# Self-attention with queries on rows: row sums and block transposes on VectorE in place of products with ones

## Chip, core and metric

One core of a Trainium2 chip runs the whole kernel. The metric is the device time of one execution, in microseconds. The kernel before took 2422.79 us (median of three runs, 2421.78 to 2422.91).

## What is computed

A layer of three parts over x (128 sequences of 32 tokens, 512 features): cross-attention to a context of 257 tokens, causal self-attention within each sequence of 32 tokens, and a linear feed-forward with one of eight matrices. The change lies in the self-attention:

```python
qkv = jnp.einsum('btd,ed->bte', x, Wqkv)
qkv = qkv.reshape(b, t, 3, H, DK).transpose(2, 0, 3, 1, 4)      # H = 16 heads of DK = 32
scores = jnp.einsum('bhtd,bhsd->bhts', q, k) * SCALE
scores = jnp.clip(scores, -10.0, 10.0)
scores = scores + mask[None, None, :, :]                        # causal
attn = jax.nn.softmax(scores, axis=-1)
out = jnp.einsum('bhts,bhsd->bhtd', attn, v)
return jnp.einsum('btd,ed->bte', out, Wout)
```

## The kernel before

The program has three phases. Phase A makes the queries of the cross-attention, phase B the cross-attention itself, and phase C, from about 1825 us on, the self-attention and the feed-forward. Only phase C (`phase_c`) is touched.

**Tiling.** The 4096 tokens are taken in 8 supertiles of 512 (`step(s)`, s = 0..7), each of 4 tiles of 128 tokens (t = 0..3); a tile holds 4 sequences (b) of 32. Features are 4 chunks (g) of 128, a chunk 4 heads (j) of 32. Each engine runs its own `step`, written out by hand; semaphores join them. Step s also finishes the feed-forward of supertile s - 1 (`feed`, `ffn_add`) and starts the transposes of s + 1 (`turn2`); step 0 has no feed-forward (`prev=False`), and step 7 no successor (`more=False`). After step 7 the last feed-forward runs in two halves.

**TensorE.** Full products are made of three f32r passes over high and low parts (`product3`, L73). `block(n)` makes the projections: n = 0..3 the queries, 4..7 the keys, both with features on partitions, and 8..11 the values, with tokens on partitions. `scores(t)` (L1516) then makes, for every g and b, a product with a 128x32 block of keys as stationary operand and a 128x128 moving block of `qb`, where the queries of four heads stand on a block diagonal of zeros; the result has the 32 keys of a sequence on partitions and (head, query) along the row. `values(t)` has for every g four products with v (L1531, into bank OT) and four with a matrix of ones (L1536, into bank DEN), which leave in DEN the softmax sum of each query, copied to 32 partitions. Each of these products is 128x32 by 128x128 in f32, on one strip of 32 columns of the array, and is recorded as two matmuls. Order of a step: nine blocks with the transposes of the previous step after blocks 3 to 6; then `scores(0)`, `feed(0)`, `block(9)`, `scores(1)`, `values(0)`, `feed(1)`, `block(10)`, `scores(2)`, `values(1)`, `feed(2)`, `block(11)`, `scores(3)`, `values(2)`, `feed(3)`, `turn2(0)`, `out(0)`, `values(3)`, and `turn2` and `out` of 1 to 3 in turn.

**ScalarE.** `evac(n)` takes a projection out of PSUM: for the queries four copies of 32 partitions onto the block diagonal (L1261), otherwise one copy (L1264, L1266). `exps(t)` is Exp (L1286). `spreads(t)` copies three of the four strips of `ex` to the block diagonal `pr` (L1144), with the keys on partitions. `o_out(t)` copies OT to `ot` (L1279); `o_high(t)` writes its high part (L1274).

**VectorE.** `mask(t)` clips and masks `ex` (L1381), `spread_last(t)` copies the fourth strip (L1144), `divide(t - 1)` is a reciprocal of all of DEN (L1377), `ffn_add` (L1370) and `out_add` (L1394) add into `res`; `low` (L1363) and the layer norms (L85 to L111) are the rest.

**GpSimd.** For each tile `ot` times `rden` (L1232) and the low part of the result (L1225); beside that the bias of the feed-forward (L1214) and the memset of `xn3`, which serves as second `pr` buffer (L1222).

The normalised result goes to the product with Wout: `out(t)` waits for `o_lo`.

## Time and profile before

| | before |
|---|---|
| median of three runs | 2422.79 us |
| profiled execution: its time | 2422.8 us |
| profiled execution: span | 2421.1 us |
| TensorE busy | 2371.5 us, 98% |
| weight loads busy | 2144.1 us, 89% |
| VectorE busy | 1520.6 us, 63% |
| ScalarE busy | 1340.7 us, 55% |
| GpSimd busy | 721.3 us, 30% |
| mean granted TensorE clock | 0.991 |

In the rows, PE is TensorE (PEld its weight loads), DVE VectorE, ACT ScalarE and POOL GpSimd; L with a number is a line of the kernel. Shares of busy time are means over three phases with different work, so a stage has to be read from its own window. Matmuls are pipelined: a matmul's recorded duration is longer than its distance to the next, and the distance is what the stream costs.

### The profile page before, as it was taken

What the parts mean: (1) busy time and instruction counts of PE and PEld (TensorE: products, weight loads), DVE (VectorE), ACT (ScalarE), POOL (GpSimd) and SP (SyncE); (2) the same over time, 40 slices, a digit from 0 to 9 for tenths busy, and PEclk for the clock granted to TensorE, in tenths of its full rate; (3) what the DMA queues carried; (4) which work ended last, traced back from release to release, by engine and by line L of the source; (5) the groups of instructions that cost most, each with busy time, mean ns of one, the idle gap of its engine ahead of it and who ended that gap; (6) DMA issues with size and microseconds to landing.
All of it is one profiled execution on the core that took longest, in us unless ns stands there. A gap on an engine that the chain in (4) does not pass through costs nothing. (4 is left out here: it accounts for less than half of the span.)

```text
span 2421.1 us, 78251 instructions
## 1 busy us (share of the span) xinstructions
PE 2371.5 (98%) x30240; PEld 2144.1 (89%) x30240; DVE 1520.6 (63%) x4410; ACT 1340.7 (55%) x3106; POOL 721.3 (30%) x555
## 2 busy tenths in 40 slices
PE   6999999999999999999999999999988999999998
PEld 5889999999999999999999999999976888888886
DVE  7756665666666666666666666666655666555546
ACT  3456665666665656655656656556645444444442
POOL 0034234324324323323323323423412222222222
PEclk9999999999999999999999999999998999999999
DMA  5432112112112112112112222211222011111101
GB/s 179 156 96 79 64 58 77 63 56 78 63 56 74 64 60 78 61 59 74 61 63 65 70 63 63 71 63 56 78 68 97 28 44 53 52 35 43 43 24 47
DMA packets 80785, 162.44 MB, mean 67 GB/s; under 512 B 10196, under 2 KB 26580, under 8 KB 80724
## 3 DMA queue, kind: packets, MB, share of 16 engines
q1 hardware_dynamic: 80724, 161.59, 20.4%
q8 instruction: 43, 0.70, 0.1%
q14 instruction: 18, 0.15, 0.0%
HBM read 136.39 MB, written 25.17 MB: 67 GB/s over the span
## 5 line engine op out<-in xcount | busy, mean ns | idle before, releaser
L175 POOL TENSOR_TENSOR split_lo<-raw,split_hi 128x512 fp32r<-128x512 f32 x256 | 336.3, 1333 | 1206.6 <-DVE raw L159 1181.2
L681 ACT ACTIVATE b_sm<-b_sm,b_rinv 128x256 f32<-128x256 f32 x512 | 219.0, 500 | 204.2 <-DVE b_rinv L761 204.2
L673 ACT ACTIVATE b_sm<-b_sm,b_low 128x257 f32<-128x257 f32 x512 | 254.9, 500 | 135.5 <-DVE b_low L747 135.4
L747 DVE CUSTOM_DVE_ANT_0 b_sm<-b_ps,b_mask 128x257 f32<-128x257 f32 x512 | 189.8, 421 | 185.9 <-issue 185.9
L957 PE MATMUL b_ps<-split_hi,wk_hi 128*128 128x256 f32 x1024 | 291.9, 285 | 3.1 <-DVE b_kt L900 3.1
L957 PE MATMUL b_ps<-wv_hi,split_hi 128*128 128x256 f32 x1024 | 292.8, 286 | 0.0
L957 PE MATMUL b_ps<-wv_lo,split_hi 128*128 128x256 f32 x1024 | 287.6, 281 | 0.0
L957 PE MATMUL b_ps<-wv_hi,split_lo 128*128 128x256 f32 x1024 | 287.0, 280 | 0.0
L957 PE MATMUL b_ps<-split_hi,wk_lo 128*128 128x256 f32 x1024 | 287.0, 280 | 0.0
L957 PE MATMUL b_ps<-split_lo,wk_hi 128*128 128x256 f32 x1024 | 286.5, 280 | 0.0
L691 ACT COPY b_pt<-b_ps 128x512 f32<-128x512 f32 x256 | 137.9, 591 | 248.6 <-PE b_ps L1001 248.6
L175 POOL TENSOR_TENSOR split_lo_rest<-sums,split_hi_rest 128x512 fp32r<-128x512 f32 x192 | 242.7, 1294 | 0.0
L957 PE MATMUL b_ps<-split_hi_rest,wk_hi_rest 128*128 128x256 f32 x768 | 224.4, 292 | 0.0
L957 PE MATMUL b_ps<-wv_hi_rest,split_hi_rest 128*128 128x256 f32 x768 | 223.5, 291 | 0.0
L957 PE MATMUL b_ps<-split_lo_rest,wk_hi_rest 128*128 128x256 f32 x768 | 217.7, 283 | 0.0
L957 PE MATMUL b_ps<-split_hi_rest,wk_lo_rest 128*128 128x256 f32 x768 | 217.5, 283 | 0.0
L957 PE MATMUL b_ps<-wv_hi_rest,split_lo_rest 128*128 128x256 f32 x768 | 217.0, 282 | 0.0
L957 PE MATMUL b_ps<-wv_lo_rest,split_hi_rest 128*128 128x256 f32 x768 | 216.9, 282 | 0.0
L792 DVE TENSOR_TENSOR v<-b_ps,b_u 128x512 f32<-128x512 f32 x128 | 88.5, 692 | 202.7 <-PE b_ps L957 202.7
L957 PEld LDWEIGHTS b_ps<-split_hi,wk_hi 128*128 128x128 f32 x1024 | 193.3, 189 | 3.6 <-DVE b_kt L900 3.6
L957 PEld LDWEIGHTS b_ps<-wv_hi,split_hi 128*128 128x128 f32 x1024 | 193.1, 189 | 1.5
L957 PEld LDWEIGHTS b_ps<-wv_lo,split_hi 128*128 128x128 f32 x1024 | 193.0, 188 | 1.4
(205 smaller groups left out, 6335.5 us busy)
## 6 DMA issues: line engine op xcount, KB each, us to landing
raw<-ctx_dram SPq DMA_DIRECT2D x128, 514.0 KB, 4.1
b_mask_raw<-mask_dram SPq DMA_DIRECT2D x256, 64.2 KB, 1.9
a_x<-x_dram SPq DMA_DIRECT2D x8, 1024.0 KB, 5.4
b_qt<-q_scratch SPq DMA_DIRECT2D x64, 128.0 KB, 2.1
b_x<-x_dram SPq DMA_DIRECT2D x32, 256.0 KB, 4.4
x_scratch<-b_x SPq DMA_DIRECT2D x32, 256.0 KB, 2.1
raw<-x_scratch SPq DMA_DIRECT2D x8, 1024.0 KB, 5.5
raw<-x_scratch SPq DMA_DIRECT2D x32, 256.0 KB, 2.6
```

What stands on the lines that cost most here:

```text
L175: pool.tensor_tensor(w["x_lo"][par][i], w["x_sum"][i], w["x_hi"][par][i].bitcast(F32), ALU.subtract).then_inc(w["x_lo_done"], 1)
L673: act.activation(sm[:, h, g, :], sm[:, h, g, :], ACT.Exp, bias=low[:, h, g:g + 1], scale=-1.0, accum_out=rsum[:, h, g:g + 1]).then_inc(exp ...
L681: i = act.activation(sm[:, h, g, 0:NK], sm[:, h, g, 0:NK], ACT.Copy, scale=rinv[:, h, g:g + 1])
L691: act.copy(pt[:, h, kc, :], ps[:, PT[kc], :]).then_inc(pt_evac, 1)
L747: dve.tensor_tensor_reduce(sm[:, h, g, :], ps[:, SC[g], 0:KEYS], mask[:, h, :], -1.0, FAR, ALU.add, ALU.min, low[:, h, g:g + 1]).then_inc( ...
L792: last = dve.tensor_tensor(out, bank(i), other[:], ALU.add)
L957: last = pe.matmul(bank(i)[:, a, :], one[:, d, rows], two[:, d, :], start=(n < 4 and (a, d, k) == (0, 0, 0)), stop=((a, d, k) == (1, 1, 2) ...
```

## The change

Scores are made with the queries on partitions: the keys go to the block diagonal (`kb`, the four-part copy now at n = 4..7), and the queries, scaled, to a plain tile `q`. So Exp's result has the query on the partition and (head, key) along the row. VectorE clips and masks it, sums each head's 32 keys along the row, inverts the 16 sums of a partition, and multiplies; then four 32x512 block transposes, one per sequence, put the normalised probabilities with keys on partitions into the diagonal blocks of `pr`. The products with ones, their bank and the copies of `spreads` and `o_out` are gone, and so are GpSimd's two operations per tile: `o_high` on ScalarE and `o_low`, now on VectorE, read the values' bank. That bank is doubled, `ex` too. GpSimd makes its constants after the stores of the previous phase, and one operation of them goes.

```diff
-        PROJ, TRN, SC, OT, DEN = (0, 1), (2, 3), (4, 5), 6, 7
+        PROJ, TRN, SC, OT = (0, 1), (2, 3), (4, 5), (6, 7)
...
+            pool.wait_ge(w["x2_stored"], 16 * QUADS)
             pool.memset(causal[:], E_HIGH).then_inc(consts, 1)
...
-                for t in range(TILES):
-                    pool.wait_ge(den_done, s * 4 + (t + 1))
-                    pool.wait_ge(o_raw, s * 4 + (t + 1))
-                    o = ot[:, t % 2].rearrange("p c q -> p (c q)")
-                    pool.tensor_tensor(o, o, rden[:, t % 2], ALU.mult).then_inc(o_done, 1)
-                    o_low(t)
...
                     if n < 4:
+
                         if n == 0:
-                            wait(act, pv_mm, s * 16)
+                            wait(act, pv_mm, s * 4)
+                        i = act.activation(q[:, n, :], bank, ACT.Copy, scale=SCALE)
+                    elif n < 8:
                         if not prev:
-                            act.wait_ge(zeroed, n + 1)
+                            act.wait_ge(zeroed, n - 3)
                         for j in range(HG):
                             r = slice(j * DK, (j + 1) * DK)
-                            i = act.activation(qb[r, n, :, j * S:(j + 1) * S],
-                                               bank[r].rearrange("p (u q) -> p u q", q=S), ACT.Copy, scale=SCALE)
-                    elif n < 8:
-                        i = act.copy(k[:, n - 4, :], bank)
+                            i = act.copy(kb[r, n - 4, :, j * S:(j + 1) * S],
+                                         bank[r].rearrange("p (u q) -> p u q", q=S))
...
                 def o_high(t):
-                    act.wait_ge(o_done, s * 4 + (t + 1))
+                    act.wait_ge(pv_mm, s * 4 + (t + 1))
...
-                    wait(act, pr_dve, s * 4 + t)
-                    wait(act, pr_act, s * 12 + 3 * t)
-                    act.activation(ex[:].rearrange("p h q -> p (h q)"), ps[:, SC[t % 2], :],
+                    wait(act, turned, s * 4 + (t - 1))
+                    act.activation(ex[:, t % 2].rearrange("p h q -> p (h q)"), ps[:, SC[t % 2], :],
                                    ACT.Exp).then_inc(exp_done, 1)
...
-                def mask(t):
+                def probabilities(t):
+
+                    e, d = ex[:, t % 2], den[:, t % 2]
                     dve.wait_ge(exp_done, s * 4 + (t + 1))
-                    dve.scalar_tensor_tensor(ex[:], ex[:], E_LOW, seen[:].unsqueeze(1).to_broadcast([P, H, S]),
+                    dve.scalar_tensor_tensor(e, e, E_LOW, seen[:].unsqueeze(1).to_broadcast([P, H, S]),
                                              ALU.max, ALU.min).then_inc(clipped, 1)
-
-                def spread_last(t):
+                    dve.wait_ge(clipped, s * 4 + (t + 1))
+                    dve.tensor_reduce(d, e, AX.X, ALU.add).then_inc(summed, 1)
+                    dve.wait_ge(summed, s * 4 + (t + 1))
+                    dve.reciprocal(d, d).then_inc(inverted, 1)
+                    dve.wait_ge(inverted, s * 4 + (t + 1))
+                    dve.tensor_tensor(e, e, d.unsqueeze(2).to_broadcast([P, H, S]), ALU.mult).then_inc(scaled, 1)
+
+                def turn(t):
+
+                    dve.wait_ge(scaled, s * 4 + (t + 1))
                     if t == 0:
                         dve.wait_ge(pr_zero, s + 2)
-                    dve.wait_ge(clipped, s * 4 + (t + 1))
-                    wait(dve, pv_mm, s * 16 + (4 * t - 4))
-                    spread(dve.tensor_copy, BT - 1, t).then_inc(pr_dve, 1)
+
+                    wait(dve, pv_mm, s * 4 + (t - 1))
+                    for b in range(BT):
+                        r = slice(b * S, (b + 1) * S)
+                        i = dve.transpose(pr[t % 2][r, :, r], ex[r, t % 2])
+                    i.then_inc(turned, 1)
+
+                def o_low(t):
+                    dve.wait_ge(o_hi, s * 4 + (t + 1))
+                    dve.tensor_tensor(xt3_lo[:, :, t * P:(t + 1) * P],
+                                      ps[:, OT[t % 2], :].rearrange("p (c q) -> p c q", q=P),
+                                      xt3_hi[:, :, t * P:(t + 1) * P].bitcast(F32), ALU.subtract).then_inc(o_lo, 1)
...
                 for t in range(TILES):
-                    mask(t)
-                    spread_last(t)
-                    if t > 0:
-                        divide(t - 1)
+                    probabilities(t)
+                    turn(t)
                     if prev:
                         ffn_add(s - 1, t)
+                    if t > 0:
+                        o_low(t - 1)
                 low2(0)
                 out_add(0)
-                divide(3)
+                o_low(3)
...
-                                          k[:, g, t * P + b * S:t * P + (b + 1) * S], qb[:, g, t * BT + b, :],
+                                          q[:, g, t * P + b * S:t * P + (b + 1) * S], kb[:, g, t * BT + b, :],
                                           start=True, stop=True)
                     i.then_inc(sc_mm, 1)
...
                     pe.wait_ge(qkv_evac, s * 12 + (9 + t))
-                    pe.wait_ge(pr_act, s * 12 + (3 * t + 3))
-                    pe.wait_ge(pr_dve, s * 4 + (t + 1))
-                    wait(pe, o_raw, s * 4 + t)
-                    wait(pe, den_done, s * 4 + t)
+                    pe.wait_ge(turned, s * 4 + (t + 1))
+                    wait(pe, o_lo, s * 4 + (t - 1))
                     for g in range(C):
                         for j in range(HG):
                             r = slice(j * DK, (j + 1) * DK)
-                            m = pr[t % 2][:, g * HG + j, :]
-                            pe.matmul(ps[r, OT, g * P:(g + 1) * P],
-                                      v[:, t, g * P + j * DK:g * P + (j + 1) * DK], m, start=True, stop=True)
-                        for j in range(HG):
-                            r = slice(j * DK, (j + 1) * DK)
-                            m = pr[t % 2][:, g * HG + j, :]
-                            i = pe.matmul(ps[r, DEN, g * P:(g + 1) * P], ones[:], m, start=True, stop=True)
-                        i.then_inc(pv_mm, 1)
+                            i = pe.matmul(ps[r, OT[t % 2], g * P:(g + 1) * P],
+                                          v[:, t, g * P + j * DK:g * P + (j + 1) * DK],
+                                          pr[t % 2][:, g * HG + j, :], start=True, stop=True)
+                    i.then_inc(pv_mm, 1)
```

## Rows read from the trace of the kernel before

**Rows 1.** The page's head and its busy time of each engine.

```profile
span 2421.1 us, 78251 instructions
PE 2371.5 (98%) x30240; PEld 2144.1 (89%) x30240; DVE 1520.6 (63%) x4410; ACT 1340.7 (55%) x3106; POOL 721.3 (30%) x555
```

**Rows 2.** Windows, step 5: length, busy time and count per engine, clock, DMA.

```profile
2178.90:2250.50 71.60, 71.60 (x657) 57.86 (x658) 43.04 (x77) 32.78 (x56) 16.86 (x11) 1.00 0.13 44
```

**Rows 3.** Timeline of TensorE, step 5: start, duration, engine, line, operation, out<-in.

```profile
2216.38 0.40 PE L1531 MATMUL c_ps<-c_pr,c_v 128*32 128x128 f32 x8
...
2224.93 0.40 PE L1531 MATMUL c_ps<-c_xn,c_v 128*32 128x128 f32 x8
...
2232.58 1.08 PE L1516 MATMUL c_ps<-c_qb,v 128*32 128x128 f32 x32
2233.47 0.40 PE L1531 MATMUL c_ps<-c_pr,c_v 128*32 128x128 f32 x8
...
2241.56 0.43 PE L1531 MATMUL c_ps<-c_xn,c_v 128*32 128x128 f32 x8
2241.80 0.40 PE L1536 MATMUL c_ps<-c_xn,c_ones 128*32 128x128 f32 x8
...
2243.11 0.40 PE L1536 MATMUL c_ps<-c_xn,c_ones 128*32 128x128 f32 x8
```

**Rows 4.** Groups by line and form, VectorE, 2030 to 2421: count, busy, mean ns, idle.

```profile
L1377 DVE RECIPROCAL c_rden<-c_ps 128x512 f32<-128x512 f32 x21 | 70.5, 3357 | 7.5 <-PE c_ps L1536 6.9
L1363 DVE TENSOR_TENSOR split_lo<-c_ps,split_hi 128x512 fp32r<-128x512 f32 x39 | 26.2, 680 | 28.2 <-ACT split_hi L1248 28.2
L85 DVE BATCH_NORM_STATS2 stats<-raw 128x6 f32<-128x512 f32 x40 | 24.8, 679 | 0.2
...
L1381 DVE SCALAR_TENSOR_TENSOR c_ex<-c_ex,c_seen 128x512 f32<-128x512 f32 x20 | 13.8, 692 | 80.9 <-ACT c_ex L1286 80.9
...
L104 DVE SCALAR_TENSOR_TENSOR small<-small 128x4 f32<-128x4 f32 x27 | 4.4, 163 | 0.9
```

**Rows 5.** Timeline of VectorE, step 5: masks of tiles 0 and 1, and copy.

```profile
2210.46 0.69 DVE L1381 SCALAR_TENSOR_TENSOR c_ex<-c_ex,c_seen 128x512 f32<-128x512 f32 x1 [5.91 <-ACT c_ex L1286]
...
2217.26 0.69 DVE L1381 SCALAR_TENSOR_TENSOR c_ex<-c_ex,c_seen 128x512 f32<-128x512 f32 x1 [3.71 <-ACT c_ex L1286]
2217.99 0.42 DVE L1144 COPY c_xn<-c_ex 32x512 f32<-32x512 f32 x1
```

**Rows 6.** Timelines of ScalarE and TensorE, step 6: evac(0) and start of block(2).

```profile
2256.36 2.40 ACT L1261 ACTIVATE c_qb<-c_ps 32x512 f32<-32x512 f32 x4 [5.17 <-PE c_ps L73]
...
2258.88 0.42 PE L73 MATMUL c_ps<-split_hi,wk_hi 128*128 128x512 f32 x1
```

**Rows 7.** Timelines, step 0: memset of xn3, values(0), mask of tile 2, values(3).

```profile
1861.04 1.80 POOL L1222 MEMSET c_xn<- 128x2048 f32 x1
...
1864.87 0.66 PE L1531 MATMUL c_ps<-c_pr,c_v 128*32 128x128 f32 x8 [2.68 <-ACT c_pr L1144]
...
1872.84 0.69 DVE L1381 SCALAR_TENSOR_TENSOR c_ex<-c_ex,c_seen 128x512 f32<-128x512 f32 x1 [1.28 <-ACT c_ex L1286]
...
1883.28 0.43 PE L1531 MATMUL c_ps<-c_xn,c_v 128*32 128x128 f32 x8 [0.25 <-DVE c_rden L1377]
```

**Rows 8.** Timeline of all engines, step 7 and tail.

```profile
2386.41 3.36 DVE L1377 RECIPROCAL c_rden<-c_ps 128x512 f32<-128x512 f32 x1 [1.15 <-PE c_ps L1536]
...
2389.68 0.63 DVE L1394 TENSOR_TENSOR raw<-c_ps,raw 128x512 f32<-128x512 f32 x1
...
2391.87 1.26 POOL L1225 TENSOR_TENSOR split_lo<-c_ot,split_hi 128x512 fp32r<-128x512 f32 x1 [0.73 <-ACT split_hi L1274]
2391.96 1.20 DVE L95 TENSOR_SCALAR small<-mv 128x2 f32<-128x2 f32 x1
...
2393.18 0.50 PE L73 MATMUL c_ps<-c_wout_hi,split_hi 128*128 128x512 f32 x1 [1.04 <-POOL split_lo L1225]
...
2396.21 0.66 PE L1581 MATMUL c_ps<-ident,c_xn 128*128 128x128 f32 x4
```

More of the change, by code:

```diff
@@ L1114, in phase_c @@
         qkv_mm, qkv_evac = sem("qkv_mm"), sem("qkv_evac")
-        sc_mm, exp_done, clipped, pr_dve = (
-            sem(n) for n in ("sc_mm", "exp_done", "clipped", "pr_dve"))
-        pr_act = sem("pr_act")
-        pv_mm, den_done = sem("pv_mm"), sem("den_done")
+        sc_mm, exp_done, clipped, summed, inverted, scaled, turned = (
+            sem(n) for n in ("sc_mm", "exp_done", "clipped", "summed", "inverted", "scaled", "turned"))
+        pv_mm = sem("pv_mm")
         pr_zero = sem("pr_zero")
-        o_raw, o_done, o_hi, o_lo = (sem(n) for n in ("o_raw", "o_done", "o_hi", "o_lo"))
+        o_hi, o_lo = sem("o_hi"), sem("o_lo")
         out_mm, x3_done, xb_done, ffn_mm, y_done = (
@@ L1139, in bank_of @@
             return PROJ[n % 2 if n < 9 else 0]
-        def spread(copy, b, t):
-            r = slice(b * S, (b + 1) * S)
-            return copy(pr[t % 2][r, :, r], ex[r])
         def steps(eng, step):
@@ L1190, in _ @@
             for g in range(C):
-                pool.memset(qb[:, g], 0.0).then_inc(zeroed, 1)
+                pool.memset(kb[:, g], 0.0).then_inc(zeroed, 1)
+            pool.wait_ge(w["x2_stored"], 16 * QUADS)
             pool.memset(causal[:], E_HIGH).then_inc(consts, 1)
@@ L1206, in _ @@
                 pool.tensor_copy(seen[r], causal[r, r]).then_inc(consts, 1)
-            pool.wait_ge(consts, 8)
+            pool.wait_ge(consts, 7)
             pool.wait_ge(bf_in, 16)
@@ L1269, in o_high @@
                 def o_high(t):
-                    act.wait_ge(o_done, s * 4 + (t + 1))
+                    act.wait_ge(pv_mm, s * 4 + (t + 1))
                     if prev:
                         act.wait_ge(ffn_mm, s * 4 + (t - 3))
-                    act.copy(xt3_hi[:, :, t * P:(t + 1) * P], ot[:, t % 2]).then_inc(o_hi, 1)
-                def o_out(t):
-                    act.wait_ge(pv_mm, s * 16 + (4 * t + 4))
-                    wait(act, o_lo, s * 4 + (t - 1))
-                    act.copy(ot[:, t % 2].rearrange("p c q -> p (c q)"), ps[:, OT, :]).then_inc(o_raw, 1)
+                    act.copy(xt3_hi[:, :, t * P:(t + 1) * P],
+                             ps[:, OT[t % 2], :].rearrange("p (c q) -> p c q", q=P)).then_inc(o_hi, 1)
                 def exps(t):
                     act.wait_ge(sc_mm, s * 4 + (t + 1))
-                    wait(act, pr_dve, s * 4 + t)
-                    wait(act, pr_act, s * 12 + 3 * t)
-                    act.activation(ex[:].rearrange("p h q -> p (h q)"), ps[:, SC[t % 2], :],
+                    wait(act, turned, s * 4 + (t - 1))
+                    act.activation(ex[:, t % 2].rearrange("p h q -> p (h q)"), ps[:, SC[t % 2], :],
                                    ACT.Exp).then_inc(exp_done, 1)
-                def spreads(t):
-                    if t == 0:
-                        act.wait_ge(pr_zero, s + 2)
-                    act.wait_ge(clipped, s * 4 + (t + 1))
-                    wait(act, pv_mm, s * 16 + (4 * t - 4))
-                    for b in range(BT - 1):
-                        spread(act.copy, b, t).then_inc(pr_act, 1)
                 def high2(c):
@@ L1307, in step @@
                 exps(0)
-                spreads(0)
                 evac(9)
                 exps(1)
-                o_out(0)
-                spreads(1)
+                o_high(0)
                 evac(10)
                 exps(2)
-                spreads(2)
-                o_high(0)
-                o_out(1)
+                o_high(1)
                 evac(11)
                 exps(3)
-                spreads(3)
-                o_high(1)
-                o_out(2)
+                o_high(2)
                 high2(0)
+                o_high(3)
                 high2(1)
-                o_high(2)
-                o_out(3)
                 high2(2)
-                o_high(3)
                 high2(3)
```

31 lines of the change are left out of this document (9 added, 22 removed).

## Prediction

> **What bounds the kernel now.** I read the page first: TensorE is busy 98% of a span of 2421.1 us [rows 1]. The profiled execution took 2422.8 us, so 1.7 us lie outside the span, and it stands within 0.01 us of the median of the three runs (2422.79); I take the terms off 2422.8. The change touches phase C alone, which runs from about 1825 us to the end: step 0 (to 1892), six steps 1 to 6 of 71.67 us each, and step 7 with the tail. The table of windows over one step says what the page can't: TensorE 71.60 of 71.60 us at a granted clock of 1.00, VectorE 43.04, ScalarE 32.78, GpSimd 16.86 [rows 2]; the other five are alike. TensorE has no gap there, so what leaves its stream shortens the step, as long as nobody feeds it late.
>
> The timeline of TensorE gives the price of one group: four products on four column strips, two passes each, "x8" in a row. In values(3) the first group with ones starts at 2241.80 and the last at 2243.11, six intervals of 0.218 us [rows 3]. The groups don't overlap: scores(3), 32 records with no ones among them, starts 0.89 us before values(2), 0.22 per group [rows 3].
>
> **What the change takes from TensorE.** The products with ones: 4 groups per tile, 4 tiles, 16 x 0.218 = 3.49 us per step. The score products swap their operands but keep their form (128x32 stationary, 128x128 moving), so they cost the same. Steps 1 to 7: 7 x 3.49 = 24.4 us, if the new chain arrives in time. Step 0 and the tail are costed apart.
>
> **What it adds to VectorE.** Before, a tile costs it the mask (0.69), one copy (0.42), the 512-column reciprocal (3.36) and ffn_add (0.69) [rows 4, 5]. The reciprocal follows the values and delays nobody in a full step; the new work all stands before them. From the end of Exp to values(t):
> - mask, as now: 0.69, and 0.04 to the next dependent operation (2217.26 to 2217.99) [rows 5]: 0.73.
> - row sum over 512 elements: no row of its own. Nearest are the statistics (0.68) and the mask (0.69) [rows 4]; 0.73 with the gap. From below a copy's 0.42, from above the reciprocal's 3.36; it reads one stream and adds, so I take the near ones.
> - reciprocal of 16 elements: 3357 ns for 512 and 163 ns for a 4-element operation [rows 4] give 6.3 ns per element; 0.163 + 12 x 0.0063 = 0.24, with the gap 0.28.
> - the multiply with a broadcast: 0.73, as the mask, which has a broadcast too.
> - four block transposes of 32x512, one per strip. No row shows one. From below the copy of the same shape, 0.42 [rows 5]; from above two cycles per element: a 512-element operation is 0.16 fixed and 0.53 streaming, so 0.16 + 1.06 = 1.22. I take 0.70, one pass as for nearly all 512-element rows [rows 4]: 2.80 for four.
>
> The sum is 2.47 + 2.80 = 5.27 us, and 0.1 until TensorE starts. The Trainium skill (VectorE: DVE Perf Modes, The three transpose paths) gives 311 ns for a 128-column block transpose in a 2-byte type; with 384 more columns at the clock it states that is an estimate of 0.71 each, and the sum would be 5.3. No row here shows it. The statistics run four in a row at 2.47 us, 0.62 each, by overlapping their ends; the same page (Two Vector instructions with no wait between them) holds an instruction back that starts in another group of 32 partitions, as each transpose does, which would be 2.8 against 2.5. The forecast doesn't move.
>
> **Does it fit?** The mask of tile 0 starts at 2210.46 [rows 5], so the transposes end at 2215.7 and TensorE could start at 2215.8; values(0) starts at 2216.38 [rows 3]. Slack 0.55 us, the tightest place: a transpose over 0.83 us stalls it. From values(0) to values(1) are 8.55 us, less 0.87 for the ones: 7.68; the same to values(2), and 8.09 - 0.87 = 7.22 to values(3) [rows 3]. VectorE needs 5.27 + ffn_add 0.69 + the new o_low 0.69 = 6.65 per tile, and Exp ends 0.9 after the previous values start (2217.26 against 2216.38). Slack there: 7.68 - 0.9 - 5.4 = 1.4, and 0.9 for tile 3. What is queued behind the new waits on VectorE (ffn_add, which frees the bank for the next feed, and o_low, needed two tiles on) is done a product early.
>
> **Other engines.** ScalarE drops twelve spreads and four copies per step. The four-part evacuation (2.4 us) moves from n = 0..3 to n = 4..7. It meets `high` (0.59) at n = 4..6: 3.0 us per block of 2.80 plus 0.44 of transposes. At n = 7 it must end under block(8) alone, before scores(0); that pattern exists now, where evac(0) ends at 2256.36 + 2.40 = 2258.76 and block(2) starts at 2258.88 all the same [rows 6]. I cost it at nothing, cover 0.1; without cover 0.1 to 0.3 us per step, 2 us in all. GpSimd loses 2.6 us per tile and the two waits that now carry the normalised values; o_high and o_low read the bank at once. Its constants now wait for the x2 stores; the memsets ahead of them last beyond those, so nothing.
>
> **Step 0** has no feed() to cover the chain. The transposes of tile 0 wait for the memset of xn3, 1861.04 + 1.80 [rows 7]; they end at 1865.6 and values(0) starts 0.9 later than 1864.87. Tile 1 ends at 1865.6 + 5.27 = 1870.9, in time. The mask of tile 2 starts at 1872.8 as now [rows 7] (its scores wait for block(10), about where it is): 1878.1. Then o_low(1) and tile 3: 1878.1 + 0.69 + 5.27 = 1884.1. values(3) starts 0.9 later than 1883.28 and is 0.87 shorter: gain 0. Bounds: at 0.42 per transpose it gains its full 3.5; at 1.22 it loses 7.
>
> **Tail.** In step 7 the product out(3) waits 1.04 us for GpSimd's split_lo, which goes [rows 8]. out_add(1) no longer stands behind the 3.36 us reciprocal, and L95 isn't stretched to 1.20 us until GpSimd's operation ends (2391.87 + 1.26 = 2393.13 against 1.20 + 2391.96) [rows 8]. The LN of the first half would be ready 2.1 us earlier; out(3) holds TensorE until 2396.21 - 1.04 - 0.87. That is 1.9, of which 0.87 is counted: 1.0 more.
>
> Sum: 2422.8 - 24.4 - 0 - 1.0 = **2397.4 us**.
>
> **Rivals.**
> A, slower: the transposes take two cycles per element, 1.22 us. The chain is 7.35 us. Tile 0 stalls 2210.46 + 7.35 + 0.1 - 2216.38 = 1.5; tile 1: ffn_add moves the mask to 2218.5, the chain ends at 2225.9, TensorE is ready at 2225.6: 0.35; tile 2 is behind by ffn_add and o_low: 1.1; tile 3 likewise 1.5. That is 4.5 per step, 32 in seven, and 7 in step 0: 2397.4 + 32 + 7 = 2436. The same walk at 1.0 per transpose gives 1.2 per step and 3.7 in step 0, 2409; it breaks even at about 1.12. For it: no row shows a 4-byte transpose. Against: single-pass streaming is what nearly every row has. The Trainium skill (VectorE: DVE Perf Modes, Rules for kernel authors) says to minimise the number of operations and calls the reduce the slowest one to put on a hot path, which speaks for this rival; it decides only where VectorE's 6.65 us per tile pass 7.2.
> B, between: transposes of 0.85 to 1.05 us or a slow reduce: 2399 to 2412, 2409 at 1.0.
> C, no change: the ones ride along beside the values and cost nothing. The spacing of 0.218 with and without them speaks against it: 2423.
> D, transposes near 0.42: step 0 gives its 3.5 too, 2394.
>
> **Numbers.** Forecast 0.74 (2394 to 2401, by step 0 and the evacuation), A 0.10, B 0.09, C 0.03, D 0.04. The range takes forecast, D and B to its middle: 2392 to 2409. A measurement of this kernel can tell about 0.2%, 5 us, from no change. Faster: forecast, D and B, 0.87; same, C and the point where A fades out: 0.03; slower, A: 0.10.
>
> **What would show it.** A block transpose 32x512 near 0.70 us; a full step of 68.2 us with TensorE busy throughout; no ScalarE or VectorE among TensorE's releasers in steps 1 to 6, `turned` in step 0; GpSimd near 6.5 and VectorE near 48 us per step; out(3) with no wait. Wrong would be: TensorE idle before the values of tile 0 in every step (the transposes or the reduce are longer), or before scores(0) (the evacuation at n = 7), or the score products at another price with their operands swapped.

## The result, and the profile after

| | before | after |
|---|---|---|
| time, median (lowest to highest) | 2422.28 us (2420.81 to 2422.91, 4 runs) | 2395.99 us (2390.14 to 2397.61, 4 runs) |
| ratio to before, 95% interval | | 0.989 (0.9874 to 0.9905) |
| profiled execution, its span | 2422.8, 2421.1 | 2396.8, 2395.1 |

The change is faster by 1.1%, and the 2397.4 us of the prediction stand 1.4 us above the median. The sum behind it doesn't hold term by term, though: a loss of 2.9 us and one of 2.0 us that it lacks are offset by 3.1 us and 1.55 us that it lacks too. The profiled execution is the place to take it apart.

The head of the page of the kernel after, beside [rows 1]:

```profile
span 2395.1 us, 75977 instructions
PE 2339.8 (98%) x29216; PEld 2113.8 (88%) x29216; DVE 1563.0 (65%) x4602; ACT 1264.0 (53%) x2978; POOL 638.2 (27%) x490
```

The table of windows over one full step's length, beside [rows 2] (columns: window and its length, then busy time and records of TensorE, weight loads, VectorE, ScalarE, GpSimd, then the granted clock of TensorE, the DMA share and GB/s):

```profile
2168.40:2236.50 68.10, 68.10 (x530) 54.50 (x529) 48.48 (x100) 23.31 (x41) 6.56 (x3) 1.00 0.14 46
```

TensorE is still busy in all of the window, at full clock, with 530 records in place of 657. VectorE has gained 5.4 us of work, ScalarE has lost 9.5 and GpSimd 10.3. GpSimd's bias additions start at 2178.73 and 2246.79, so the step is 68.06 us, where it was 71.67: 3.6 us off, forecast 3.49.

The chain that now stands between Exp and the values, on VectorE's timeline (columns: start, duration, engine, line, operation, output and input, shapes, count, and in brackets the idle time before and who ended it):

```profile
2199.49 0.69 DVE L1336 SCALAR_TENSOR_TENSOR c_ex<-c_ex,c_seen 128x512 f32<-128x512 f32 x1 [4.11 <-ACT c_ex L1261]
2200.21 0.69 DVE L1339 TENSOR_REDUCE c_den<-c_ex 128x16 f32<-128x512 f32 x1
2200.93 0.25 DVE L1341 RECIPROCAL c_den<-c_den 128x16 f32<-128x16 f32 x1
2201.22 0.69 DVE L1343 TENSOR_TENSOR c_ex<-c_ex,c_den 128x512 f32<-128x512 f32 x1
2202.12 2.85 DVE L1354 STREAM_TRANSPOSE c_pr<-c_ex 32x512 f32<-32x512 f32 x4 [0.21 <-DVE c_ex L1343]
2205.01 0.69 DVE L1329 TENSOR_TENSOR raw<-c_ps,raw 128x512 f32<-128x512 f32 x1
2206.21 0.69 DVE L1336 SCALAR_TENSOR_TENSOR c_ex<-c_ex,c_seen 128x512 f32<-128x512 f32 x1 [0.51 <-ACT c_ex L1261]
```

And TensorE in the same stretch, beside [rows 3]:

```profile
2204.10 0.40 PE L73 MATMUL c_ps<-c_wv_hi,split_lo 128*128 128x512 f32 x1
2204.43 1.08 PE L1488 MATMUL c_ps<-c_kb,v 128*32 128x128 f32 x32
2205.33 0.94 PE L1500 MATMUL c_ps<-c_pr,c_v 128*32 128x128 f32 x27
...
2212.10 0.75 PE L1488 MATMUL c_ps<-c_kb,v 128*32 128x128 f32 x20
```

The transposes of tile 0 end at 2202.12 + 2.85 = 2204.97, 0.36 us before TensorE starts its values. So the chain fits, with less to spare than forecast: the 0.55 us of the prediction already leave out 0.1 for TensorE's start, and counted in the same way 0.26 are left. From scores(1) to scores(2) are 7.67 us. The scores still take 0.90 us before the values start, as before.

How the 26.0 us of span divide, by starts on the two timelines:

| stretch | before | after | gain |
|---|---|---|---|
| start of phase C (first transpose through the identity) | 1825.59 | 1824.04 | 1.55 |
| from there to the first scores | 31.52 | 33.53 | -2.0 |
| from there to the first bias (step 0) | 45.99 | 48.89 | -2.9 |
| six steps, from the first bias to the last full one | 429.92 | 408.36 | 21.6 |
| from there to the end | 88.08 | 80.28 | 7.8 |

The start of phase C depends on phases A and B, which the change doesn't touch; it lies between 1823.35 and 1826.54 in all profiles here. The last row holds one more step (3.6), the waits of the tail that went (about 1.0, as forecast) and 3.1 us besides. The six steps come to 71.65 us each before and 68.06 after.

Step 0 is the part that went against the forecast. ScalarE there, and TensorE and VectorE behind it:

```profile
1852.09 2.35 ACT L1243 COPY c_kb<-c_ps 32x512 f32<-32x512 f32 x4 [0.46 <-PE c_ps L73]
1854.88 2.35 ACT L1243 COPY c_kb<-c_ps 32x512 f32<-32x512 f32 x4 [0.44 <-PE c_ps L73]
1857.25 1.90 ACT L187 CAST wo_hi<-c_xn 128x2048 fp32r<-128x2048 f32 x1
1859.18 0.58 ACT L1246 COPY c_v<-c_ps 128x512 f32<-128x512 f32 x1
```

```profile
1859.19 2.29 DVE L193 TENSOR_TENSOR wo_lo<-c_xn,wo_hi 128x2048 fp32r<-128x2048 f32 x1 [10.55 <-ACT wo_hi L187]
...
1863.12 0.69 DVE L1343 TENSOR_TENSOR c_ex<-c_ex,c_den 128x512 f32<-128x512 f32 x1
1865.29 2.85 DVE L1354 STREAM_TRANSPOSE c_pr<-c_ex 32x512 f32<-32x512 f32 x4 [1.48 <-POOL c_xn L1212]
```

```profile
1861.63 1.81 POOL L1200 MEMSET c_pr<- 128x2048 f32 x1 [26.98 <-DVE wo_lo L193]
1863.38 1.80 POOL L1212 MEMSET c_xn<- 128x2048 f32 x1
```

```profile
1868.29 1.93 PE L1500 MATMUL c_ps<-c_pr,c_v 128*32 128x128 f32 x32 [4.39 <-DVE c_pr L1354]
1870.15 0.80 PE L73 MATMUL c_ps<-c_wv_hi,split_hi 128*128 128x512 f32 x1
1870.75 0.63 PE L73 MATMUL c_ps<-c_wv_lo,split_hi 128*128 128x512 f32 x1
```

The buffer that the second memset clears is still the staging of the last weight: the cast to `wo_hi` reads it, then the subtraction to `wo_lo`, and only then may GpSimd clear it and VectorE transpose into it (tile 0's own memset waits for the same subtraction). That cast follows `evac(7)` on ScalarE. `evac(7)` was one copy of 0.59 us; now it is four of 2.35 together. Before, the same rows of ScalarE and VectorE were:

```profile
1854.42 0.59 ACT L1264 COPY v<-c_ps 128x512 f32<-128x512 f32 x1 [2.21 <-PE c_ps L73]
1854.90 1.91 ACT L187 CAST wo_hi<-c_xn 128x2048 fp32r<-128x2048 f32 x1
```

```profile
1856.85 2.29 DVE L193 TENSOR_TENSOR wo_lo<-c_xn,wo_hi 128x2048 fp32r<-128x2048 f32 x1 [6.42 <-ACT wo_hi L187]
```

Against the first scores (1857.11 and 1857.57) the cast stands 1.89 us later. The transposes then take 2.85 us after the memset where a copy of 0.42 us ended the wait before. TensorE idles 4.39 us ahead of values(0), where it idled 2.68 [rows 7], and it comes back at half clock (granted clock 0.50, the level of 1.2 GHz): the product intervals are 0.43 us until 1872.9, and 0.23 afterwards. The kernel before came back at half clock too, but only until 1867.4, for 2.5 us in place of 4.6.

The cast holds up a second thing. `evac(8)` stands behind it on ScalarE (the last of its rows above), and block(9) on TensorE waits for the bank that `evac(8)` empties:

```profile
1859.82 0.50 PE L73 MATMUL c_ps<-c_wv_hi,split_hi 128*128 128x512 f32 x1 [1.17 <-ACT c_v L1246]
```

The kernel before has no such wait. Here it costs nothing by itself, since values(0) behind it waits for VectorE anyway.

### The profile page after: what moved, and what is told of

It reads as the page before. It is cut to its first block and busy times, and to the rows that moved or that the text cites. A ratio compares the mean times of both kernels' runs of the same rounds, so it can differ in the third digit from the quotient of the medians.

```text
span 2395.1 us, 75977 instructions
## 1 busy us (share of the span) xinstructions
PE 2339.8 (98%) x29216; PEld 2113.8 (88%) x29216; DVE 1563.0 (65%) x4602; ACT 1264.0 (53%) x2978; POOL 638.2 (27%) x490
## 5 line engine op out<-in xcount | busy, mean ns | idle before, releaser
L957 PEld LDWEIGHTS b_ps<-wv_hi,split_lo 128*128 128x128 f32 x1024 | 193.0, 188 | 1.8 <-issue 1.8
```

The costliest lines, as they stand in the source:

```text
L957: last = pe.matmul(bank(i)[:, a, :], one[:, d, rows], two[:, d, :], start=(n < 4 and (a, d, k) == (0, 0, 0)), stop=((a, d, k) == (1, 1, 2) ...
```

## The experiments

The runs are from three chips, so what compares times is the ratio to the kernel before on the same chip; "step" is the distance of bias starts of full steps, and "step 0" the stretch from the first scores to the first bias, in each run's profile.

**The changed kernel once more, and the kernel before without its products with ones.** The first theory: the whole gain of a step is the ones leaving TensorE's stream, and the new chain on VectorE neither gives nor costs anything there. The rival: part of it comes from shorter chains on the other engines. `e0_after_again` is the changed kernel. `e2_before_no_ones` is the kernel before with the ones products left out; its reciprocal reads the bias tile in their place, so its output is normalised by the wrong sums, and all its other work stands.

> The changed kernel unaltered, for a closer ratio and a second look at what differs by chance. Theory: steps 1 to 6 stay at 68.06 us each and the values start 0.36 us after the last transpose of tile 0; only the stretches with a clock under 1.00 (head of phase C, step 0, tail) move, so that the median lies at 2394 to 2398 and the ratio at 0.989. Rival: the 7.8 us that the last step and the tail gained in the first profile (3.6 from the products with ones, 1.0 from the wait of out(3), 3.1 from two halves of the last product that ran 5.87 us instead of 7.41) belong to the change in full; then the tail runs at clock 1.00 again. If it was chance, the two halves take about 7.4 us in some profiles of the changed kernel.

```diff
--- before.py
@@ values
-                            pe.matmul(ps[r, OT, g * P:(g + 1) * P],
-                                      v[:, t, g * P + j * DK:g * P + (j + 1) * DK], m, start=True, stop=True)
-                        for j in range(HG):
-                            r = slice(j * DK, (j + 1) * DK)
-                            m = pr[t % 2][:, g * HG + j, :]
-                            i = pe.matmul(ps[r, DEN, g * P:(g + 1) * P], ones[:], m, start=True, stop=True)
+                            i = pe.matmul(ps[r, OT, g * P:(g + 1) * P],
+                                          v[:, t, g * P + j * DK:g * P + (j + 1) * DK], m, start=True, stop=True)
...
-                    dve.reciprocal(rden[:, t % 2], ps[:, DEN, :]).then_inc(den_done, 1)
+                    dve.reciprocal(rden[:, t % 2], bf[:]).then_inc(den_done, 1)
...
                     dve.wait_ge(consts, 8)
+                    dve.wait_ge(bf_in, 16)
```

> The kernel before with the products with ones left out and nothing else moved; the reciprocal of 512 columns reads the bias tile in SBUF in place of the bank of sums, so the division is by something else and the output is not the reference's. It does alone the part of the change that was costed. Theory: a full step falls to 68.1 us with the old chain of spreads, reciprocal and GpSimd still hidden; step 0 gains about 2.5, and out(3) of the last step still waits 1.0 us: 2393 to 2396 us, as good as the changed kernel or up to 3 us better, since step 0 doesn't lose. Rival (the new order of VectorE's work is worth something in a full step): steps of 69 us or more, 2400 or above.

Measured: `e0` 2397.93 us, ratio 0.9897 (0.9882 to 0.9912), step 68.06, step 0 48.90. `e2` 2395.33 us, ratio 0.9897 (0.9879 to 0.9916), step 68.13, step 0 45.69. The table of windows over a step of `e2`:

```profile
2170.00:2238.13 68.13, 68.13 (x529) 54.42 (x528) 42.68 (x76) 32.65 (x57) 16.82 (x11) 1.00 0.14 46
```

VectorE, ScalarE and GpSimd have the load of the kernel before, and the step is the changed kernel's. The gain of a full step is the ones products, and the relief of ScalarE and GpSimd is worth at most the 0.07 us between the two steps. Step 0 was a miss: I expected the ones to take 2.5 us off it, and it became only 0.3 us shorter. Waits for the reciprocal (0.50 and 1.27 us, line 1377, where the kernel before has one of 0.25) took 1.5 us of the 3.5 that the ones are worth. The clock took another 1.5: from values(0) to scores(2) are 6.80 us, where the kernel before needs 6.20 with the ones in it, because the granted clock is 0.50 until 1870.0, 5.8 us long.

```profile
1864.16 1.94 PE L1532 MATMUL c_ps<-c_pr,c_v 128*32 128x128 f32 x32 [2.66 <-ACT c_pr L1144]
...
1870.03 0.54 PE L73 MATMUL c_ps<-c_wv_hi,split_hi 128*128 128x512 f32 x1
```

**The values twice.** The same theory from the other side: give TensorE back the time of the ones in the changed kernel.

```diff
--- after.py
-                        for j in range(HG):
+                        for j in tuple(range(HG)) * 2:
```

> The changed kernel with each group of four value products issued twice in a row into the same bank (the result is the same); TensorE gets back as many columns as the ones had. Theory (the whole gain of a full step is TensorE's stream): a step goes from 68.06 to 71.6 us, seven of them cost 24.8, step 0 2 to 3 more: 2422 to 2424 us. Rival (part of the gain comes from the relief of ScalarE and GpSimd, not from TensorE's columns): a step stays under 71 us and the time under 2418.

Measured: 2421.82 us, ratio 0.9998 (0.9989 to 1.0008), step 71.56. 3.50 us more per step for 16 more groups, 0.219 each: in a full step the new form of the kernel is worth the products that it saves and 0.1 us besides (71.56 against 71.65).

**The casts of step 0 earlier.** The theory on step 0: the cast behind `evac(7)` sets the memset, and so the transposes. The rival: it is the transposes' own length, which moving the cast doesn't change.

```diff
--- after.py
-                    if not prev and n in (3, 7):
-                        self_weight_high(act, w, 3 + (n == 7))
+                    if not prev and n in (1, 2):
+                        self_weight_high(act, w, 2 + n)
```

> The changed kernel with the two weight casts of step 0 on ScalarE moved from behind evac(3) and evac(7) to behind evac(1) and evac(2), where a one-copy evacuation of 0.60 us leaves ScalarE idle 2.2 us per block. Theory (step 0 lost 1.8 us because the cast of the last weight stands behind the four-part evac(7), and with it the low part on VectorE, both memsets on GpSimd and so the first transposes; and some more because TensorE idled 4.4 us and ran on at half clock): values(0) starts 3.6 us earlier and the idle time before it falls to about 1 us; 4 to 6 us less in all, 2390 to 2392. Rival (step 0 is bound by VectorE's chain of the later tiles, and the head start is given back at values(2) and values(3)): 0 to 2 us less, 2394 to 2396.

> The kernel with the two casts early once more, to see whether its gain holds beside the changed kernel. Theory: 5.5 us less in step 0 by its profile (43.4 against 48.9 from the first scores to the first bias), so 3 to 6 us less in the medians, 2391 to 2395. Rival (most of it was chance of the clock): medians within 2 us of each other.

Measured: `e3` 2393.76 us, ratio 0.9888 (0.9873 to 0.9903), step 0 43.40; `e9`, the same kernel on another chip, 2394.4 us, ratio 0.989 (0.9874 to 0.9907), step 0 44.83. In `e3` VectorE goes from Exp to the transposes without a wait, and TensorE's idle time is half of what it was. The table of waits of TensorE in phase C of `e3` (columns: who waited, at which line, for whom, us in total, times, longest):

```profile
PE c_ps L1500 <- issue: 2.3, 2, 1.5
PE c_ps L1500 <- DVE c_pr L1354: 2.2, 1, 2.2
```

Both profiles confirm the cause: step 0 is 5.5 and 4.1 us shorter than in `e0`. In both, 3.4 us of this are the earlier start of values(0), 7.31 us after the first scores in place of 10.72; the rest is the clock. I had expected an idle time of about 1 us and got 2.2, since the chain of tile 0 (5.3 us with nothing to cover it) becomes the limit when the memset no longer is. The medians are 4.2 and, beside `e8_after_third`, 3.2 us lower than the changed kernel's on the same chip; the median of `e3` doesn't reach the 2390 to 2392 us that I expected of it. The intervals of the ratios overlap, so I take from these times only that part of what step 0 gains reaches the end.

The two profiles of this kernel also separate the clock from the wait. TensorE idles 2.2 us before values(0) in both. In `e3` values(0) then runs in 1.08 us and the granted clock is 1.00 up to scores(2); in `e9` it takes 1.94, and the granted clock is 0.50 until 1865.7, a little into the block behind it. From values(0) to scores(2) are 4.01 and 5.49 us; that makes the 1.4 us between their steps 0.

**The first memset earlier.** The other half of that chain: `pr` is free one subtraction earlier than `xn3`, and tile 0 needs only `pr`.

```diff
--- after.py
             pool.wait_ge(bf_in, 16)
-            pool.wait_ge(w_lo_done, 5)
+            pool.wait_ge(w_lo_done, 4)
             pool.memset(pr[0][:], 0.0).then_inc(pr_zero, 1)
+            pool.wait_ge(w_lo_done, 5)
...
-                    if t == 0:
+                    if t == 0 and not prev:
+                        dve.wait_ge(pr_zero, 1)
+                    if t == 1:
                         dve.wait_ge(pr_zero, s + 2)
```

> The changed kernel with the memset of the first pr buffer in step 0 made as soon as the fourth weight is split, and tile 0 waiting for that memset alone; tile 1 waits for the second. It takes the memsets out of the chain before values(0), and leaves the late cast of the last weight in. Theory (of the 4.4 us that TensorE idles there, 1.5 are the memsets and the rest the cast and VectorE's chain): values(0) 1.4 us earlier, from the first scores to the first bias 47.4 in place of 48.9, about 1.5 us less in all. Rival (step 0 ends by the chain of tiles 2 and 3, which doesn't start earlier): the 48.9 stay.

Measured: 2395.49 us, ratio 0.9889 (0.9872 to 0.9905), step 0 46.88.

```profile
1866.56 1.08 PE L1503 MATMUL c_ps<-c_pr,c_v 128*32 128x128 f32 x32 [2.95 <-DVE c_pr L1357]
```

The transposes of tile 0 follow the multiply at once, though the cast stands where it stood. values(0) starts 9.29 us after the first scores in place of 10.72. It runs at full clock, but the block behind it doesn't: the granted clock falls to 0.50 at 1867.7, and its products are 0.43 us apart until 1871.1. From values(0) to scores(2) are 5.56 us in place of 6.15, another 0.6.

```profile
1868.06 0.63 PE L73 MATMUL c_ps<-c_wv_lo,split_hi 128*128 128x512 f32 x1
...
1871.32 0.40 PE L73 MATMUL c_ps<-c_wv_hi,split_hi 128*128 128x512 f32 x1
```

So of the 3.4 us by which `e3` starts values(0) earlier, the memsets are 1.4. The other 2.0 are the cast and its subtraction standing in front of Exp on ScalarE and of the mask on VectorE. The waits of values(2) and values(3), 1.23 and 1.47 us, stay as in the changed kernel.

**Longer transposes.** The rival A of the prediction, imitated by two and by four further transposes per tile into a tile that nobody reads (so eight per tile in the second, the four strips at twice their price).

```diff
--- after.py
+        extra = sb("extra", [P, 2, H, S])
...
                     wait(dve, pv_mm, s * 4 + (t - 1))
+                    for b in range(2):
+                        r = slice(b * S, (b + 1) * S)
+                        dve.transpose(extra[r, t % 2], ex[r, t % 2])
```

> The changed kernel with two more 32x512 block transposes per tile, into a tile that nobody reads, ahead of the four; the result is the same. It spends the cover: 1.42 us more between Exp and the values of each tile. Theory (the walk of the prediction with the measured durations: 5.48 us from mask to last transpose for tile 0, slack 0.36): tile 0 stalls TensorE 1.2 us, tiles 1 and 2 about nothing (VectorE needs 8.1 us per tile with ffn_add and o_low, TensorE is ready after 7.7, but the masks catch up), tile 3 0.8: a full step of 70.0 to 70.2 us, step 0 about 4 longer, 2413 to 2417 us. Rival (VectorE is busy 48.5 of 68.1 us, 54 with the two, so most of it stays hidden): a step under 69 us, 2404 or less.

> As the kernel with two more, with four more: 2.84 us, as if a transpose took 1.42 us. Theory, same walk: stalls of 2.6, 1.1, 1.8 and 2.2 us, a full step of 75.8 us, step 0 11 us longer, 2458 to 2465 us, well above the kernel before. Rival (busy share decides; VectorE would be busy 60 of 68 us): steps under 71 us.

Measured: `e4` 2415.61 us, ratio 0.997 (0.9959 to 0.9982), step 70.05, step 0 53.36. `e5` 2464.42 us, ratio 1.0174 (1.0157 to 1.0191), step 75.73 (two of them 77.3 and 77.45), step 0 58.26. TensorE in a step of `e4`, and its waits in steps 1 to 7 there:

```profile
2219.12 1.08 PE L1504 MATMUL c_ps<-c_pr,c_v 128*32 128x128 f32 x32 [0.95 <-DVE c_pr L1358]
```

```profile
PE c_ps L1504 <- issue: 6.8, 9, 1.1
PE c_ps L1504 <- DVE c_pr L1358: 4.7, 5, 1.0
```

In the changed kernel the same view has no such line for these steps. And the table of windows over a step of `e5`:

```profile
2170.00:2245.73 75.73, 68.75 (x529) 54.30 (x528) 59.31 (x117) 23.31 (x40) 6.54 (x3) 1.00 0.12 42
```

TensorE idles 7 us of it. So the wait ahead of the values is the one that would have decided, in the place and near the size of the walk: 1.4 us more per tile cost 2.0 us a step, 2.8 us more cost 7.7. Between them the kernel crosses from faster to slower.

**One transpose for the four.** Are the strips' transposes serial because they must be? `e6_one_transpose` transposes the whole 128x512 tile in one instruction; the blocks land in one strip of columns and not on the diagonal.

```diff
--- after.py
-                    for b in range(BT):
-                        r = slice(b * S, (b + 1) * S)
-                        i = dve.transpose(pr[t % 2][r, :, r], ex[r, t % 2])
+                    i = dve.transpose(pr[t % 2][:, :, 0:S], ex[:, t % 2])
```

> The changed kernel with one 128x512 block transpose per tile in place of the four of 32x512; it writes all four strips into the same 32 columns of each head, so the probabilities of three of four sequences aren't where the values products look for them and the output is not the reference's. Theory (four strips run in parallel inside one instruction, and the four instructions cost 2.84 us only because they follow each other): 0.70 us for the one, a full step unchanged at 68.06 us, since the chain was hidden there; step 0, where the chain is not hidden, 5 to 6 us shorter: from the first scores to the first bias 43 to 44 us in place of 48.9, 2391 to 2393 us. Rival (a transpose instruction works through the strips one after the other): 2.8 us for the one, nothing changes.

Measured: 2390.77 us, ratio 0.9869 (0.9852 to 0.9885), step 68.04 to 68.08, step 0 41.64. The groups of the transposed tile, first of the changed kernel, then of `e6` (durations in ns, least, median, most; then first and last start):

```profile
L1354 DVE STREAM_TRANSPOSE c_pr<-c_ex x64: 699/702/709, 1865.3 to 2354.6; 32x512 f32<-32x512 f32 x64
```

```profile
L1352 DVE STREAM_TRANSPOSE c_pr<-c_ex x16: 711/711/712, 1864.5 to 2344.4; 128x512 f32<-128x512 f32 x16
```

Four times the partitions cost 9 ns. (`e6` leaves out the placing of three of the four strips, so its output is not the reference's.) The full steps don't move, since the chain was hidden there. Step 0, where it isn't, is 7.3 us shorter than in `e0`, where 5 to 6 were expected: 2.1 us because values(0) starts 8.59 us after the first scores in place of 10.72, 2.1 because TensorE runs at a granted clock of 1.00 from there (4.01 us to scores(2) in place of 6.15), and the rest is mostly the waits of values(2) and values(3), 2.7 us, which are gone.

**Both together.** `e10_one_transpose_placed` has the early casts, one transpose of 128x512 into a buffer of its own, and four copies onto the diagonal, three of them on ScalarE ahead of `evac(9)` to `evac(11)`. TensorE's values wait for both kinds of copy.

```diff
--- after.py
+                def place(t):
+                    act.wait_ge(turned, s * 4 + (t + 1))
+                    if t == 0:
+                        act.wait_ge(pr_zero, s + 2)
+                    wait(act, pv_mm, s * 4 + (t - 1))
+                    for b in range(BT - 1):
+                        r = slice(b * S, (b + 1) * S)
+                        i = act.copy(pr[t % 2][r, :, r], tr[r, t % 2])
+                    i.then_inc(put_act, 1)
...
-                    for b in range(BT):
-                        r = slice(b * S, (b + 1) * S)
-                        i = dve.transpose(pr[t % 2][r, :, r], ex[r, t % 2])
-                    i.then_inc(turned, 1)
+                    dve.transpose(tr[:, t % 2], ex[:, t % 2]).then_inc(turned, 1)
...
+                    r = slice((BT - 1) * S, BT * S)
+                    dve.tensor_copy(pr[t % 2][r, :, r], tr[r, t % 2]).then_inc(put_dve, 1)
```

> The changed kernel unaltered, beside the next two on the same chip. Theory (2.0 us of the changed kernel's first two profiles, 33.5 us instead of 31.5 from the first transpose of phase C to the first scores, were chance of the clock there, as five of the variants had 31.4 to 31.5): this profile may show either length, and the stretch from the first scores to the first bias stays 48.9 us. Rival (the change itself makes the head longer): 33.5 again.

> The kernel with early casts, and one 128x512 transpose per tile (0.71 us measured) into a compact tile, from which ScalarE copies three strips to the block diagonal and VectorE one. The result is the reference's. Theory: VectorE's work per tile falls by 2.84 - 0.71 - 0.42 = 1.7 us, and the way from Exp to the values stays at 3.2 + 0.7 + three copies of 0.6 = 5.7 us with their waits, near the 5.5 of now; full steps stay at 68.06 us because TensorE is the bound, and the only place to gain is step 0, 1 to 2 us: 2390 to 2393. Rival (the copies delay evac(9) and Exp on ScalarE, which has to keep its order, and the values of tile 0 come late): steps of 68.4 us or more, 2395 or above.

Measured on the same chip: `e8` (the changed kernel) 2397.61 us, ratio 0.9899 (0.9882 to 0.9915); `e9` 2394.4; `e10` 2392.82 us, ratio 0.9887 (0.9871 to 0.9904), step 68.06, step 0 44.58. The groups of the buffer `tr` in `e10`:

```profile
L1273 ACT COPY c_pr<-c_tr x48: 613/619/624, 1862.4 to 2349.9; 32x512 f32<-32x512 f32 x48
...
L1365 DVE STREAM_TRANSPOSE c_tr<-c_ex x32: 711/711/712, 1861.6 to 2355.5; 128x512 f32<-128x512 f32 x32
L1371 DVE COPY c_pr<-c_tr x16: 423/423/424, 1862.4 to 2348.7; 32x512 f32<-32x512 f32 x16
```

Three copies of 0.62 us on ScalarE, less the overlap of their ends, are most of what one transpose saves, and TensorE waits 1.95, 1.14, 1.15 and 1.75 us for them in step 0. Its step 0 is 0.25 us shorter than that of `e9` and 1.2 longer than that of `e3`, which like `e10` has the granted clock at 1.00 behind values(0); the 1 to 2 us that I expected there are not gained. It has the lowest median of the versions that leave nothing out, some 5 us under the changed kernel, but `e3` and `e9` come within 1.6 us of it with a change of two lines, and the intervals don't part them.

**Two stretches that move by themselves.** In all profiles, from the first transposes through the identity to the first scores, and the two halves of the last product (chain of work that ended last):

| run | kernel | to the first scores | last two product halves |
|---|---|---|---|
| before | before | 31.52 | 7.42, 7.41 |
| `e2` | before, no ones | 31.52 | 5.87, 5.87 |
| after, `e0`, `e8` | after | 33.53, 33.52, 33.53 | 5.87 or 5.88 |
| `e1` | values twice | 31.47 | 5.87, 5.88 |
| `e3`, `e9` | early casts | 30.90, 31.55 | 5.87 and 7.43; 7.42, 7.42 |
| `e4`, `e5` | two, four more transposes | 31.53, 32.36 | 5.87 and 7.43; 5.87 and 7.42 |
| `e6`, `e7` | one transpose; early memset | 31.48, 31.44 | 7.42, 7.42; 5.87 and 7.43 |
| `e10` | placed | 33.14 | 5.87, 5.88 |

The chain of work that ended last, after and in `e6` (columns: start, us, what):

```profile
2376.54 5.87 PE c_ps L73 x24
...
2385.23 5.88 PE c_ps L73 x24
```

```profile
2368.46 7.42 PE c_ps L73 x24
...
2378.70 7.42 PE c_ps L73 x24
```

The same 24 products take 5.87 or 7.42 us, and one kernel (`e3` and `e9`) shows both. Over the two halves of the changed kernel the granted clock is 1.00 and 1.00, over those of the kernel before and of `e6` 0.77. The kernel before, by one edit that leaves the tail's products alone, goes from 7.42 to 5.87. So the 3.1 us at the end are the clock's and no work that the change takes away. That all three profiles of the changed kernel have the fast halves, and the one profile of the kernel before the slow ones, doesn't show how often either would. For the head the windows say what differs, 12 us from the second group of transposes on, after, then `e7`, then before:

```profile
1826.00:1838.00 12.00, 10.53 (x33) 8.34 (x34) 4.29 (x5) 3.67 (x4) 8.34 (x10) 0.60 1.03 366
```

```profile
1827.80:1839.80 12.00, 10.54 (x42) 8.30 (x43) 4.25 (x4) 4.27 (x5) 8.26 (x10) 0.86 1.02 372
```

```profile
1827.60:1839.60 12.00, 10.58 (x42) 8.28 (x43) 4.23 (x4) 7.36 (x11) 8.57 (x11) 0.86 1.02 374
```

TensorE's busy time is the same; at a granted clock of 0.60 it holds 33 products, at 0.86 it holds 42. Whether this loss belongs to the changed kernel is open. `e8` was to tell, and it went the way of its rival: three of three profiles of the changed kernel show 33.5 us, and `e10` has 33.1. Against it stand the seven profiles of its other variants with 30.9 to 32.4. In `e1` and `e6` every edit lies behind the first scores, so what runs before them is the changed kernel's, and they show 31.47 and 31.48, as the kernel before does. The work that the change puts there can't be the cause by itself; why the clock comes back later in these three profiles and in that of `e10` isn't shown. The Trainium skill (TensorE: Matmul & The Clock Gate, What's actually happening) says that the number of slow products at a kernel's start varies from one run of it to another; `e3` and `e9`, one kernel with 1.08 and 1.94 us for the same values(0), show such a variation in the middle of a kernel.

## Why the prediction held, and where its steps missed

- **TensorE's stream sets the step.** Right. Step 68.06 us against 68.2; `e2` has it without the new chain and `e1` loses it without the ones.
- **The price of a group.** 3.49 per step forecast, 3.6 measured between bias starts, 3.50 by `e1` and 3.5 by `e2`. The 0.1 above the price of the groups comes with the new form of the kernel; its cause is open.
- **The chain on VectorE.** Forecast 5.27 us from mask to the last transpose; 5.48 for tile 0 and 5.3 for the others. Row sum 0.69 against 0.686 measured, reciprocal 0.24 against 0.253, multiply 0.69 against 0.692, block transpose 0.70 against 0.702. The four transposes take 2.85 us and not 2.80: no overlap of their ends. The Trainium skill (VectorE: DVE Perf Modes, Two Vector instructions with no wait between them) says that an instruction which starts in another group of 32 partitions is held until every earlier one has finished, and the 2.85 us agree; transposes of one group in a row, to compare with, are in no run. The 0.21 us between the multiply and tile 0's transposes, in five of the steps, isn't in the sum; it is most of the lost slack (0.26 against 0.55).
- **VectorE as the bound (rival A).** It didn't come about, and `e4` and `e5` show that its wait was real: 1.4 us more per tile still left 0.3% of gain, 2.8 us more lost 1.7%. The walk by tiles gave 1.2 us per step for 1.2 us more per tile and 4.5 for 2.1; measured are 2.0 for 1.4 and 7.7 for 2.8, which continue that line.
- **The four-part evacuation.** In steps 1 to 6 no wait of TensorE stands against it: the last product starts at 2197.30 and the scores at 2197.63, 0.33 later, as before. Costed at nothing, and right.
- **Other engines.** GpSimd 6.56 and VectorE 48.48 us per step against 6.5 and 48; ScalarE's and GpSimd's relief is worth nothing in a full step (`e2`: 68.13 without it, 68.06 with it).
- **Step 0: the term that missed.** "gain 0" was a loss of 2.9 us. The prediction took the memset of `xn3` at its old time, 1861.04, and moved only what follows it. But the evacuation that it had moved from n = 0..3 to n = 4..7 has `self_weight_high` behind it at n = 7, and the memset waits for that cast through `wo_lo`. This is 1.89 us; the step after the memset is 1.08 in place of 0.9; and the forecast of 0.87 us for the missing ones in values(0) came to 0.04, because the clock was down for values(0) (1.86 us for 3.20) and for the block behind it too (4.29 for 2.99). 1.89 + 0.18 + 0.83 = 2.9. The prediction costed the four-part evacuation by its cover in full steps and took step 0 as if nothing stood behind it. `e3` and `e7`, each taking one side of the wait away, get 5.5 and 2.0 us back, of which 3.4 and 1.4 are the start of values(0) and the rest is the clock. The later part of the step went as worked out, only 2.9 us later: the waits of values(2) and values(3) (1.23 + 1.47) take the 2.6 us of their ones.
- **Tail.** out(3) has no wait, and L95 takes 0.17 us again: the 1.0 us is there. The 3.1 us beside it are the clock's (granted 1.00 in both halves, 0.77 before), and the prediction neither had them nor could.
- **Head.** 2.0 us of loss at a lower granted clock (0.60 against 0.86), no part of the sum, cause open beyond that.

The total: 2397.4 + 2.9 (step 0) + 2.0 (head) - 1.55 (start) - 3.1 (tail) - 0.7 (seven steps at 3.59) = 2396.95, where the profiled execution took 2396.8. Without the two that offset them the first two would have made it 2402: still in the range of 2392 to 2409, but past the 2401 at which the forecast's own bounds end. The mechanism of the full steps was right; that the total came within 1.4 us of the median is luck, as the 4.9 us that it lacks on one side are met by 5.35 on the other.

## What to carry to other kernels

When an evacuation or a copy gets longer and moves along its engine's queue, list what stands behind it there in the first iteration as well as in the steady one: casts of weights and memsets of shared staging often stand only there, with no feed to cover them. A chain of small operations that a full stream hides costs its whole length once, in the iteration without cover. And before a difference of a few us at the ends of a kernel is put down to an edit, look at the same products' duration in a second profile of the same kernel: here 1.5 us per half product came and went with the clock.

## What was not expected of the hardware

- A block transpose of 128x512 in f32 takes 0.711 us and one of 32x512 0.702 us: four times the partitions cost 0.009 us. Split into four strips it costs 2.85 us.
- 24 products take 5.87 or 7.42 us in the same kernel (`e3`, `e9`), and a wait of TensorE is followed by half clock in one profile and not in the next: at once after 2.2 us idle in `e9`, not at all after the same in `e3` and `e6`, at once after 2.68 in the kernel before, and only 1.2 us after the wait's end where it was 2.95 (`e7`). The length of the wait alone doesn't tell.
- A row sum of 512 elements to 16 takes 0.686 us, as the other operations on that row; a reciprocal takes 0.253 us for 16 elements and 3.36 for 512 [rows 4], so moving it to the sums is worth 3.1 us of VectorE a tile.
- Between the multiply and the transposes of tile 0 stand 0.21 us of idle in five full steps, where dependent operations elsewhere on VectorE follow each other in 0.04. Tile 0 has one wait more than the others there, the one for the memset, which has long been done by then. `e7` moves that wait to tile 1, and the idle time moves with it, again in five steps:

```profile
2206.50 2.85 DVE L1357 STREAM_TRANSPOSE c_xn<-c_ex 32x512 f32<-32x512 f32 x4 [0.19 <-DVE c_ex L1344]
```

From the start of the multiply to that of the transposes, tile 0 goes from 0.90 to 0.81 us and tile 1 from 0.73 to 0.88. So here a wait on a condition that is already met costs 0.1 to 0.15 us; why tile 0 keeps 0.08 us of the gap, and why steps 1 and 7 have none at either tile, isn't shown.
